# Expert results gathered into their own buffers and summed by GpSimd and VectorE; block rows loaded seven blocks ahead

## The chip, the cores and the metric

The kernel runs on one core of one Trainium2 chip. The time is that of one execution on the device in microseconds (us), as the median of repeated runs. The engines are TensorE (PE in the rows; PEld its weight loads), VectorE (DVE), ScalarE (ACT), GpSimd (POOL) and SyncE (SP). DMAs are issued from the queues of SP, ScalarE and GpSimd, and all are carried by the core's 16 DMA engines.

## The reference

There are 1354 rows of 256 values. One attention layer is followed by a mixture of 8 experts of which each row takes its 2 best:

```python
x = x + softmax(q @ k.T / 16 + 2 * adj) @ v            # q, k, v from layernorm(x)
xf = layernorm(x)
probs = softmax(xf @ router_w + router_b)              # 8 experts
topk_p, topk_i = top_k(probs, 2)
h = xf @ w1[e] + b1[e]
gated = silu(h @ wg[e] + bg[e]) * (h @ wv[e] + bv[e])
y = gated @ w2[e] + b2[e]
out = x + sum over the 2 chosen experts of gate * y
```

Everything is float32.

## The kernel before

The rows are 11 tiles of 128 (`TILES` is 11; the last tile, number 10, has 74 rows). After the attention, `x1` in SBUF holds the residual of every row. While the attention runs, the products of `w1` with `wg` and `wv` are made on TensorE and stored in DRAM. GpSimd then scatters the normalised rows (`scatter`, L618), sorted by expert, into the DRAM buffer `expert_rows` (`xs`), each expert's part padded to whole blocks of 128 rows. There are at most `BLOCKS` = 29 blocks, whose order is that of the experts, 0 to 7; which expert a block has is read from a table at run time.

The expert stage is written out by hand as one in-order program per engine, `experts(s)` for step s, with semaphores between them. In step s:

- TensorE multiplies block s by the gate weights, transposes the rows of block s + 1 (`turn_rows`, L1280, which waits for `rows_in`), multiplies block s by the up weights, transposes the gated result of block s - 1 (L1338), and multiplies block s - 2 by the down weights (all products on L1304).
- ScalarE copies the transposed rows (`rows_hi`, L721), applies silu (L969), copies the transposed gated result, then issues two DMAs: the store of block s - 3's result to the DRAM buffer `expert_out` (`ys`, L980), which waits until the store before it has landed (`y_out`), and the load of the rows of block s + 3 into one of `ROWS` = 4 buffers `xblk` (`load_rows`, L945). In steps 1 and 2 it also casts the weights of expert 2 (`slot_hi`, `down_hi`).
- VectorE adds the biases (L1746, L1755), makes the low parts (L1357), the gated product (L1762), and the sum with the last bias (`ysum`, L1774).
- SP loads the weights of experts 3 to 7 and their biases (L459, L463, L472) as buffers come free. GpSimd makes the low parts of the weights (L679 to L692).

The end of GpSimd's program gathers the results. For each row, the smaller number of its two experts is choice 0, the larger choice 1. The loop runs over the 11 tiles for choice 0, then over the 11 tiles for choice 1. A gather waits until as many blocks have been stored as `needs[k, t]` says (a table made at run time from the routing), and a gather of choice 1 also waits for the same tile's gather of choice 0. It is an indirect DMA that adds into `x1`:

```python
pool.indirect_dma_start(
    out=x1[:n, t, :], out_offset=None, in_=ys,
    in_offset=bass.IndirectOffsetOnAxis(ap=ypos_i[:n, t, k:k + 1], axis=0),
    compute_op=ALU.add).then_inc(gathered[t][k], 16)
```

SP stores the output in four DMAs: tiles 0 to 3, 4 to 7 and 8 to 9 (L543), and tile 10 (L546), each when the choice 1 gathers of its tiles have landed. It ends when these stores and all 29 block stores have landed.

Of the kernel before, what the change touches and what calls it, by code (L numbers as in the profile page):

```python
# [5 lines left out]
P = 128  # L6
ALU = mybir.AluOpType
# [40 lines left out]
def attention_then_top2_experts(  # L48
# [4 lines left out]

    N, D = x.shape
    E, _, H = w1.shape
    TOPK = 2
    TILES = -(-N // P)
# [3 lines left out]
    BLOCKS = (TOPK * N + E - 1 + E * (P - 1)) // P  # L61
# [11 lines left out]
    B_AT = [sum(B_SIZES[:i]) for i in range(3)]  # L73
    B_SIZE = sum(B_SIZES)
    B_SLOTS = 3
    ROWS, YSUMS = 4, 3
    VW = D + 2
    CHUNKS = [(c, min(BANK, N - c)) for c in range(0, N, BANK)]
    PER = BANK // P
    GROUPS = [(g, min(PER, TILES - g)) for g in range(0, TILES, PER)]  # L80

    FIRST = 2
    ROW = D + E

    FACTORS = [(0, 2 * PER), (2 * PER, TILES - 2 * PER)]
# [2 lines left out]
    def width(t):  # L88
        return LAST if t == TILES - 1 else P
# [4 lines left out]
    with ExitStack() as ctx:  # L94
        def sem(name):
            return ctx.enter_context(nc.semaphore(name))
# [23 lines left out]
        x1 = keep.place("x1", [P, TILES, D])  # L120
# [56 lines left out]
        ypos_i = keep.place("ypos_i", [P, TILES, TOPK], I32)  # L177
# [78 lines left out]
        moe = Area(moe_at, comb_free)  # L256
# [2 lines left out]
        gated = moe.place("gated", [P, 2, H])  # L259
        silu = moe.place("silu", [P, H])  # L260
        gT = [[moe.place(f"gT{i}_{s}", [P, KH, P], F32R) for s in ("hi", "lo")] for i in range(2)]
        ysum = moe.place("ysum", [P, YSUMS, D])

        ps = ctx.enter_context(nc.psum_tensor("ps", [P, 8, BANK], F32))
# [17 lines left out]
        ys = nc.dram_tensor("expert_out", [BLOCKS * P, D], F32, kind="Internal").ap()  # L282
# [28 lines left out]
        mix_mm, mix_sum, inv_done = sem("mix_mm"), sem("mix_sum"), sem("inv_done")  # L311
# [18 lines left out]
        y_mm, y_sum, y_out = sem("y_mm"), sem("y_sum"), sem("y_out")  # L330
        gate_max, gate_exp, gate_inv, gate_done = sem("gate_max"), sem("gate_exp"), sem("gate_inv"), sem("gate_done")
        gate_kept = sem("gate_kept")
        gathered = [[sem(f"gathered{t}_{k}") for k in range(TOPK)] for t in range(TILES)]
        result_out = sem("result_out")
        pool_passed, ys_cleared = sem("pool_passed"), sem("ys_cleared")

        def r32(ap):
# [49 lines left out]
        def _(sp):  # L387
# [149 lines left out]
                load_down(e)  # L537
                load_bias(e)

            for t0, t1 in ((0, 4), (4, 8), (8, TILES - 1)):  # L540
                for t in range(t0, t1):
                    sp.wait_ge(gathered[t][1], 16)
                sp.dma_start(out[t0 * P:t1 * P, :].rearrange("(t p) d -> p t d", p=P), x1[:, t0:t1, :]  # L543
                             ).then_inc(result_out, 16)
            sp.wait_ge(gathered[TILES - 1][1], 16)
            sp.dma_start(out[span(TILES - 1, LAST), :], x1[:LAST, TILES - 1, :]).then_inc(result_out, 16)  # L546
            sp.wait_ge(result_out, 64)
            sp.wait_ge(y_out, 16 * BLOCKS)
# [2 lines left out]
        def _(pool):  # L551
            G = nc.gpsimd
# [148 lines left out]
                product_lo(e)  # L701
                down_lo(e)

            pool.wait_ge(mix_sum, TILES)
            for k in range(TOPK):
                for t in range(TILES):
                    n = width(t)
                    done = pool.value_load(needs[0:1, k, t:t + 1], min_val=1, max_val=BLOCKS)
                    pool.wait_ge(y_out, 16 * done)
                    pool.sem_inc(pool_passed)  # L710
                    if k == 1:
                        pool.wait_ge(gathered[t][0], 16)
                    pool.indirect_dma_start(  # L713
                        out=x1[:n, t, :], out_offset=None, in_=ys,
                        in_offset=bass.IndirectOffsetOnAxis(ap=ypos_i[:n, t, k:k + 1], axis=0),
                        compute_op=ALU.add).then_inc(gathered[t][k], 16)

        @block.scalar
        def _(act):
# [221 lines left out]
            def load_rows(b):  # L941
                if b >= ROWS:
                    act.wait_ge(bT_mm, b - ROWS + 1)
                row = act.value_load(at(block_row[0:1, :], b), min_val=0, max_val=E * REGION - P)
                act.dma_start(xblk[:, b % ROWS, :], xs[bass.ds(row, P), :]).then_inc(rows_in[b % ROWS], 16)  # L945
# [16 lines left out]
            def experts(s):  # L962
                if s + 1 < BLOCKS:
                    rows_hi(s + 1)
                if 0 <= s < BLOCKS:
                    act.wait_ge(g_sum, s + 1)
                    if s >= 1:
                        act.wait_ge(gated_done, s)
                    nc.scalar.activation(silu[:, :], ps[:, BANK_G[s % 2], :], ACT.Silu).then_inc(silu_done, 1)  # L969
                if 0 <= s - 1 < BLOCKS:  # L970
                    act.wait_ge(gT_mm, s)
                    if s >= 3:
                        act.wait_ge(y_mm, s - 2)
                    copy(gT[(s - 1) % 2][0][:, :, :], by_k(ps[:, BANK_GT[(s - 1) % 2], :], KH)).then_inc(gT_hi, 1)
                if 0 <= s - 3 < BLOCKS:
                    b = s - 3
                    act.wait_ge(y_sum, b + 1)
                    if b > 0:
                        act.wait_ge(y_out, 16 * b)
                    act.dma_start(ys[span(b, P), :], ysum[:, b % YSUMS, :]).then_inc(y_out, 16)  # L980
                if s + 3 < BLOCKS:
                    load_rows(s + 3)
                if s == 1:
                    slot_hi(2)
                if s == 2:
                    down_hi(2)
# [366 lines left out]
        def _(dve):  # L1353
# [422 lines left out]
            for s in range(BLOCKS + 2):  # L1776
                experts(s)

# [1 line left out]
_INS = ["x", "adj", "L0_gnn_Wq", "L0_gnn_bq", "L0_gnn_Wk", "L0_gnn_bk", "L0_gnn_Wv", "L0_gnn_bv",  # L1780
        "L0_ffn_router_w", "L0_ffn_router_b", "L0_ffn_w1", "L0_ffn_b1", "L0_ffn_wg", "L0_ffn_bg",
# [18 lines left out]
```

## Time and profile before

| | before |
|---|---|
| timed runs, median of 3 | 426.5 us (425.34 to 427.04) |
| the profiled execution's own time | 422.78 us |
| its span, first to last instruction | 420.8 us |
| TensorE busy | 385.2 us, 92% |
| VectorE busy | 308.9 us, 73% |
| GpSimd busy | 272.1 us, 65% |
| ScalarE busy | 181.4 us, 43% |
| mean granted TensorE clock | 0.974 of full |
| DMA moved | 90.00 MB, mean 214 GB/s |

The profile is one execution. Times in its rows are microseconds from the start of the span; an arrow in brackets tells how long an engine sat idle before an instruction and what ended that. Busy GpSimd time on a DMA row is the making of the DMA's descriptors; the data move afterwards. The chain is followed back from the last instruction: each piece is released by the one before it.

### The profile page before, as it was taken

The page shows a single profiled execution, that of the slowest core. Times are in us where ns is not written, and L with a number is a line of the kernel's source. Part 1 is how long each engine was busy: PE and PEld are TensorE (multiplying, and loading weights), DVE is VectorE, ACT ScalarE, POOL GpSimd, SP SyncE. Part 2 cuts the span into 40 slices and gives each one's busy share as a digit, 9 for nine tenths or more (in the row PEclk, how much of TensorE's full clock was granted, in tenths as well). Part 3 has the DMA queues.
Part 4 walks back from the last instruction along what each step waited for, and adds up shares of the span by engine and source line. Part 5 has one row for each costly group of instructions (what it writes and reads, how often), then busy time and mean ns, then how long its engine had stood idle before and what let it go on. Part 6 is the DMA issues. An engine that isn't in the chain of part 4 may idle for free.

```text
span 420.8 us, 8223 instructions
## 1 busy us (share of the span) xinstructions
PE 385.2 (92%) x2273; PEld 332.0 (79%) x2273; DVE 308.9 (73%) x779; ACT 181.4 (43%) x333; POOL 272.1 (65%) x281
## 2 busy tenths in 40 slices
PE   1899989999999999999999796999999999999970
PEld 1788869879889889899788574788888788888860
DVE  4786887978789778888797992677766667777740
ACT  1375584463653654554553351643333233333310
POOL 3743949977386596596687651795997732445781
PEclk9899999999999999999999896999999999999996
DMA  6971569868879789788669955747776622445573
GB/s 209 299 280 53 171 226 324 271 199 275 259 229 303 240 249 326 219 253 284 215 215 353 351 184 189 233 142 263 266 261 205 233 67 65 91 89 102 93 179 90
DMA packets 57285, 90.00 MB, mean 214 GB/s; under 512 B 5430, under 2 KB 38286, under 8 KB 56220
## 3 DMA queue, kind: packets, MB, share of 16 engines
q1 hardware_dynamic: 43060, 75.70, 55.0%
q0 software_dynamic: 5408, 5.65, 6.9%
q10 hardware_dynamic: 8776, 8.14, 6.5%
q8 instruction: 21, 0.34, 0.3%
q14 instruction: 20, 0.16, 0.1%
HBM read 56.25 MB, written 33.22 MB: 213 GB/s over the span
## 4 chain that ended last, share of the span: by engine, by line
PE 71%; DVE 10%; DMA 8%; issue 4%; POOL 2%; ACT 1%; POOLq 1%; ACTq 1%; DVEq 0%
PE ps L995 26%; PE ps L1304 24%; PE ps L1199 6%; DMA xblk<-expert_rows 5%; PE ps L1201 3%; DVE acc L1416 3%; PE ps L1338 3%; PE ps L1147 2%; PE ps L1280 2%; PE ps L1049 1%; DMA expert_rows<-xn_all,posi_all 1%; DMA x<-in_x 1%; POOL expert_rows L618 1%; PE ps L1157 1%; DMA expert_out<-ysum 1%
## 5 line engine op out<-in xcount | busy, mean ns | idle before, releaser
L592 POOL TENSOR_TENSOR lo<-raw,hi 128x512 fp32r<-128x512 f32 x62 | 80.8, 1333 | 53.0 <-DVE acc L1416 48.6
L1304 PE MATMUL ps<-weights,bT_hi 128*128 x232 | 72.8, 395 | 0.0
L713 POOL DMA_INDIRECT x<-expert_out,ypos_i x22 | 35.6, 1620 | 36.0 <-DMA expert_out<-ysum 32.6
L995 PE MATMUL ps<-hi,w1T_lo 128*128 128x512 f32 x128 | 53.8, 421 | 1.1 <-DVE w1T_lo L1357 1.0
L995 PE MATMUL ps<-hi,w1T_hi 128*128 128x512 f32 x128 | 51.6, 403 | 0.0
L995 PE MATMUL ps<-lo,w1T_hi 128*128 128x512 f32 x128 | 51.6, 403 | 0.0
L1304 PEld LDWEIGHTS ps<-weights,bT_hi 128*128 128x128 f32 x232 | 43.7, 188 | 7.7
L1304 PE MATMUL ps<-weights,bT_lo 128*128 x116 | 48.5, 418 | 0.3 <-issue 0.3
L1199 PE MATMUL ps<-v,pT_hi 128*128 128x256 f32 (+3 forms) x242 | 44.9, 286 | 0.7 <-DVE pT_lo L1357 0.7
L1416 DVE SCALAR_TENSOR_TENSOR acc<-raw,b1T,acc 128x512 f32<-128x512 f32 x48 | 42.0, 876 | 1.4
L1746 DVE TENSOR_TENSOR ps<-ps,bias 128x512 f32<-128x512 f32 x29 | 20.3, 699 | 30.8 <-PE ps L1304 24.7
L1304 PE MATMUL ps<-weights,gT_hi 128*128 x232 | 42.5, 281 | 0.0
L721 ACT ACTIVATE bT_hi<-ps 128x256 fp32r<-128x256 f32 x29 | 11.2, 384 | 69.1 <-PE ps L1280 66.6
L721 ACT ACTIVATE ring<-ps 128x512 f32<-128x512 f32 x28 | 16.7, 595 | 50.2 <-PE ps L995 47.2
L1199 PEld LDWEIGHTS ps<-v,pT_hi 128*128 128x128 f32 (+3 forms) x242 | 36.8, 186 | 0.9 <-DVE pT_lo L1357 0.9
L1304 PE MATMUL ps<-weights,gT_lo 128*128 x116 | 35.0, 302 | 1.6 <-DVE ysum L1774 1.6
L1304 PEld LDWEIGHTS ps<-weights,gT_hi 128*128 128x128 f32 x232 | 35.6, 189 | 0.0
L1201 PE MATMUL ps<-v,pT_lo 128*128 128x256 f32 (+3 forms) x121 | 34.2, 282 | 0.0
L682 POOL TENSOR_TENSOR weights<-landed,weights 128x2048 fp32r<-128x2048 f32 x7 | 32.3, 4610 | 2.8 <-ACT weights L721 2.4
L618 POOL DMA_INDIRECT expert_rows<-xn_all,posi_all x22 | 24.8, 1125 | 9.6 <-issue 4.5
L1357 DVE TENSOR_TENSOR pT_lo<-ps,pT_hi 128x512 fp32r<-128x512 f32 (+5 forms) x44 | 20.3, 502 | 14.2 <-ACT pT_hi L721 14.2
L721 ACT ACTIVATE hi<-raw 128x2048 fp32r<-128x2048 f32 x16 | 30.4, 1899 | 0.0
(221 smaller groups left out, 961.1 us busy)
## 6 DMA issues: line engine op xcount, KB each, us to landing
expert_rows<-zeros SPq DMA_DIRECT2D x11, 1056.0 KB, 11.0
raw<-in_L_ffn_wg SPq DMA_DIRECT2D x8, 1024.0 KB, 6.6
raw<-in_L_ffn_wv SPq DMA_DIRECT2D x8, 1024.0 KB, 7.1
products<-ring SPq DMA_DIRECT2D x28, 256.0 KB, 5.4
landed<-products SPq DMA_DIRECT2D x7, 1024.0 KB, 7.4
adj_sb<-in_adj SPq DMA_DIRECT2D x10, 677.0 KB
bias<-biases SPq DMA_DIRECT2D x8, 640.0 KB, 5.7
w1raw<-in_L_ffn_w SPq DMA_DIRECT2D x8, 512.0 KB
```

Of the source, the lines that this page charges most:

```text
L592: G.tensor_tensor(lo[j % RAWS][:, k, :], raw[j % RAWS][:, k, :], r32(hi[j % HIS][:, k, :]), ALU.subtract).then_inc(m_lo, 1)
L618: pool.indirect_dma_start(out=xs, out_offset=bass.IndirectOffsetOnAxis(ap=posi_all[:n, t, k:k + 1], axis=0), in_=xn2_all[:n, t, :], in_off ...
L682: G.tensor_tensor(weights[:, e % SLOTS, AT_LO:AT_LO + C_SIZE], landed[:, e % SLOTS, AT_LO:AT_LO + C_SIZE], r32(weights[:, e % SLOTS, AT_HI ...
L713: pool.indirect_dma_start(out=x1[:n, t, :], out_offset=None, in_=ys, in_offset=bass.IndirectOffsetOnAxis(ap=ypos_i[:n, t, k:k + 1], axis=0 ...
L721: return nc.scalar.activation(o, i, ACT.Copy)
L995: last = nc.tensor.matmul(o, a, b, start=begins and n == 0, stop=ends and n == len(m) - 1)
L1199: nc.tensor.matmul(ps[:n, MIX, 0:D], pT[0][:w, k, :n], v[:w, k, i, :], start=k == 0 and i == 1, stop=False)
L1201: last = nc.tensor.matmul(ps[:n, MIX, 0:D], pT[1][:w, k, :n], v[:w, k, 0, :], start=False, stop=k == TILES - 1)
L1304: last = nc.tensor.matmul(o, stationary[i][:, k, :], part(e, ats[j] + k * width, width), start=n == 0, stop=n == len(m) - 1)
L1357: return V.tensor_tensor(o, a, b, ALU.subtract)
L1416: V.scalar_tensor_tensor(acc[j % ACCS][:, :], buf[:, k, :], b1T[:, e * KH + k:e * KH + k + 1], first_row[:, :] if k == 0 else acc[j % ACCS ...
L1746: V.tensor_tensor(ps[:, BANK_G[s % 2], :], ps[:, BANK_G[s % 2], :], bias_part(e_gu, 0), ALU.add).then_inc(g_sum, 1)
```

## The change

Three things change. The rows of the blocks get 8 buffers instead of 4; ScalarE loads two blocks' rows in each of steps 0 to 3 (blocks 3 to 10), and from step 4 on those of block s + 7. The gathers no longer add: each writes its 128 x 256 values into a buffer of its own, `picked`, of 11 x 2 x 256 values per partition, and a gather of choice 1 waits for none of choice 0. The sums are made by engines: GpSimd adds all 11 tiles of choice 0 (`add_first`, three gathers behind the gather of that tile) and, behind its last gather, choice 1 of tiles 0 to 7 (`add_second`; `ON_POOL` is 8); VectorE adds choice 1 of tiles 8 to 10 (`add_last`) behind its last expert step. SP's output stores are the same four, and wait for these sums.

```diff
--- before.py
+++ after.py
@@ -73,13 +73,15 @@
     B_AT = [sum(B_SIZES[:i]) for i in range(3)]
     B_SIZE = sum(B_SIZES)
     B_SLOTS = 3
-    ROWS, YSUMS = 4, 3
+    ROWS, YSUMS = 8, 3
+    AHEAD = ROWS - 1
     VW = D + 2
     CHUNKS = [(c, min(BANK, N - c)) for c in range(0, N, BANK)]
     PER = BANK // P
     GROUPS = [(g, min(PER, TILES - g)) for g in range(0, TILES, PER)]
 
     FIRST = 2
+    ON_POOL = TILES - 3
     ROW = D + E
 
     FACTORS = [(0, 2 * PER), (2 * PER, TILES - 2 * PER)]
@@ -259,6 +261,7 @@
         gated = moe.place("gated", [P, 2, H])
         silu = moe.place("silu", [P, H])
         gT = [[moe.place(f"gT{i}_{s}", [P, KH, P], F32R) for s in ("hi", "lo")] for i in range(2)]
+        picked = moe.place("picked", [P, TILES, TOPK, D])
         ysum = moe.place("ysum", [P, YSUMS, D])
 
         ps = ctx.enter_context(nc.psum_tensor("ps", [P, 8, BANK], F32))
@@ -330,8 +333,10 @@
         y_mm, y_sum, y_out = sem("y_mm"), sem("y_sum"), sem("y_out")
         gate_max, gate_exp, gate_inv, gate_done = sem("gate_max"), sem("gate_exp"), sem("gate_inv"), sem("gate_done")
         gate_kept = sem("gate_kept")
-        gathered = [[sem(f"gathered{t}_{k}") for k in range(TOPK)] for t in range(TILES)]
-        result_out = sem("result_out")
+        first_in = [sem(f"first_in{i}") for i in range(4)]
+        second_in = [sem(f"second_in{t}") for t in range(TILES)]
+        first_added, second_added, last_added, result_out = (
+            sem("first_added"), sem("second_added"), sem("last_added"), sem("result_out"))
         pool_passed, ys_cleared = sem("pool_passed"), sem("ys_cleared")
 
         def r32(ap):
@@ -537,12 +542,14 @@
                 load_down(e)
                 load_bias(e)
 
-            for t0, t1 in ((0, 4), (4, 8), (8, TILES - 1)):
-                for t in range(t0, t1):
-                    sp.wait_ge(gathered[t][1], 16)
+            for t0, t1 in ((0, 4), (4, ON_POOL), (ON_POOL, TILES - 1)):
+                if t1 <= ON_POOL:
+                    sp.wait_ge(second_added, t1)
+                else:
+                    sp.wait_ge(last_added, t1 - ON_POOL)
                 sp.dma_start(out[t0 * P:t1 * P, :].rearrange("(t p) d -> p t d", p=P), x1[:, t0:t1, :]
                              ).then_inc(result_out, 16)
-            sp.wait_ge(gathered[TILES - 1][1], 16)
+            sp.wait_ge(last_added, TILES - ON_POOL)
             sp.dma_start(out[span(TILES - 1, LAST), :], x1[:LAST, TILES - 1, :]).then_inc(result_out, 16)
             sp.wait_ge(result_out, 64)
             sp.wait_ge(y_out, 16 * BLOCKS)
@@ -701,19 +708,34 @@
                 product_lo(e)
                 down_lo(e)
 
-            pool.wait_ge(mix_sum, TILES)
+            def add_first(t):
+                n = width(t)
+                pool.wait_ge(first_in[t % 4], 16 * (t // 4 + 1))
+                pool.wait_ge(mix_sum, TILES)
+                G.tensor_tensor(x1[:n, t, :], x1[:n, t, :], picked[:n, t, 0, :], ALU.add).then_inc(first_added, 1)
+
+            def add_second(t):
+                n = width(t)
+                pool.wait_ge(second_in[t], 16)
+                pool.wait_ge(first_added, t + 1)
+                G.tensor_tensor(x1[:n, t, :], x1[:n, t, :], picked[:n, t, 1, :], ALU.add).then_inc(second_added, 1)
+
             for k in range(TOPK):
                 for t in range(TILES):
+                    if k == 0 and t >= 3:
+                        add_first(t - 3)
+                    if k == 1 and t < 3:
+                        add_first(TILES - 3 + t)
                     n = width(t)
                     done = pool.value_load(needs[0:1, k, t:t + 1], min_val=1, max_val=BLOCKS)
                     pool.wait_ge(y_out, 16 * done)
                     pool.sem_inc(pool_passed)
-                    if k == 1:
-                        pool.wait_ge(gathered[t][0], 16)
                     pool.indirect_dma_start(
-                        out=x1[:n, t, :], out_offset=None, in_=ys,
-                        in_offset=bass.IndirectOffsetOnAxis(ap=ypos_i[:n, t, k:k + 1], axis=0),
-                        compute_op=ALU.add).then_inc(gathered[t][k], 16)
+                        out=picked[:n, t, k, :], out_offset=None, in_=ys,
+                        in_offset=bass.IndirectOffsetOnAxis(ap=ypos_i[:n, t, k:k + 1], axis=0)
+                        ).then_inc(second_in[t] if k else first_in[t % 4], 16)
+            for t in range(ON_POOL):
+                add_second(t)
 
         @block.scalar
         def _(act):
@@ -978,8 +1000,11 @@
                     if b > 0:
                         act.wait_ge(y_out, 16 * b)
                     act.dma_start(ys[span(b, P), :], ysum[:, b % YSUMS, :]).then_inc(y_out, 16)
-                if s + 3 < BLOCKS:
-                    load_rows(s + 3)
+                if s < 4:
+                    load_rows(2 * s + 3)
+                    load_rows(2 * s + 4)
+                elif s + AHEAD < BLOCKS:
+                    load_rows(s + AHEAD)
                 if s == 1:
                     slot_hi(2)
                 if s == 2:
@@ -1776,6 +1801,15 @@
             for s in range(BLOCKS + 2):
                 experts(s)
 
+            def add_last(t):
+                n = width(t)
+                dve.wait_ge(second_in[t], 16)
+                dve.wait_ge(first_added, t + 1)
+                V.tensor_tensor(x1[:n, t, :], x1[:n, t, :], picked[:n, t, 1, :], ALU.add).then_inc(last_added, 1)
+
+            for t in range(ON_POOL, TILES):
+                add_last(t)
+
 # ---- launch: one core; inputs and outputs as the reference has them ----
 _INS = ["x", "adj", "L0_gnn_Wq", "L0_gnn_bq", "L0_gnn_Wk", "L0_gnn_bk", "L0_gnn_Wv", "L0_gnn_bv",
         "L0_ffn_router_w", "L0_ffn_router_b", "L0_ffn_w1", "L0_ffn_b1", "L0_ffn_wg", "L0_ffn_bg",
```

## Rows read from the trace of the kernel before

**Rows 1.** The page's chain: share of the span by engine.

```profile
PE 71%; DVE 10%; DMA 8%; issue 4%; POOL 2%; ACT 1%; POOLq 1%; ACTq 1%; DVEq 0%
```

**Rows 2.** Busy time by stretch: length, engines (instructions), clock, DMA share, GB/s.

```profile
305.00:341.50 36.50, 35.12 (x213) 29.75 (x212) 24.74 (x49) 10.86 (x21) 29.00 (x12) 1.00 0.63 214
341.50:390.00 48.50, 48.50 (x301) 42.34 (x300) 35.18 (x70) 15.83 (x30) 17.82 (x11) 1.00 0.40 82
...
418.00:420.00 2.00, 0.00 (x0) 0.00 (x0) 0.00 (x0) 0.00 (x0) 0.00 (x0) 0.50 0.13 38
```

**Rows 3.** Timeline of TensorE, transposes of rows: start, length, what.

```profile
310.00 0.38 PE L1280 MATMUL ps<-ident,xblk 128*128 128x128 f32 x2
...
341.48 0.38 PE L1280 MATMUL ps<-ident,xblk 128*128 128x128 f32 x2
...
346.35 0.38 PE L1280 MATMUL ps<-ident,xblk 128*128 128x128 f32 x2
```

**Rows 4.** The chain in order of time, several stretches: start, length, what.

```profile
249.34 5.31 DMA expert_rows<-xn_all,posi_all
...
273.24 2.82 PE ps L1304 x18
...
307.44 0.34 ACTq L980
...
308.49 6.93 DMA xblk<-expert_rows
...
331.29 5.09 DMA xblk<-expert_rows
...
402.26 3.22 DMA expert_out<-ysum
```

**Rows 5.** Timeline of GpSimd, gathers: start, length, what, idle before.

```profile
390.14 1.57 POOL L713 DMA_INDIRECT x<-expert_out,ypos_i  x1 [1.23 <-DMA expert_out<-ysum]
...
396.31 1.55 POOL L713 DMA_INDIRECT x<-expert_out,ypos_i  x1 [0.89 <-DMA expert_out<-ysum]
...
409.30 2.30 POOL L713 DMA_INDIRECT x<-expert_out,ypos_i  x1 [0.30 <-issue]
```

**Rows 6.** Timeline of SP's queue, end of the span.

```profile
400.63 12.39 SPq L543 DMA_DIRECT2D out<-x  x3
417.24 0.30 SPq L546 DMA_DIRECT2D out<-x  x1
```

**Rows 7.** Timeline of VectorE, its last instruction.

```profile
409.27 0.48 DVE L1774 SCALAR_TENSOR_TENSOR ysum<-bias,gate_col,ps 128x256 f32<-128x256 f32 x1 [2.21 <-PE ps L1304]
```

**Rows 8.** Timeline of ScalarE and its queue, three stretches.

```profile
270.66 1.92 ACT L721 ACTIVATE weights<-landed 128x2048 fp32r<-128x2048 f32 x1 [0.65 <-issue]
272.48 0.37 ACT L721 ACTIVATE bT_hi<-ps 128x256 fp32r<-128x256 f32 x1
...
316.81 0.38 ACT L721 ACTIVATE bT_hi<-ps 128x256 fp32r<-128x256 f32 x1 [3.96 <-PE ps L1280]
...
392.49 0.34 ACTq L980 DMA_DIRECT2D expert_out<-ysum  x1
```

**Rows 9.** Timeline of GpSimd, scatters: one of 128 rows, the last of 74.

```profile
241.13 0.96 POOL L618 DMA_INDIRECT expert_rows<-xn_all,posi_all  x1 [0.30 <-issue]
...
249.34 1.35 POOL L618 DMA_INDIRECT expert_rows<-xn_all,posi_all  x1 [0.30 <-issue]
```

**Rows 10.** GpSimd's DMA queue, 0 to 300 and 300 to 420.8: packets, MB, share.

```profile
q0 software_dynamic: 1312, 2.87, 2.8%
...
q0 software_dynamic: 4096, 2.78, 16.9%
```

**Rows 11.** Waits from 285 on: us in total, times, longest.

```profile
POOL x L713 <- DMA expert_out<-ysum: 32.6, 11, 11.2
```

**Rows 12.** GpSimd's additions of 256 columns: ns minimum/median/maximum, first and last start.

```profile
L589 POOL TENSOR_TENSOR x<-x,bv_row x11: 731/736/930, 56.4 to 201.2; 128x256 f32<-128x256 f32 x10, 74x256 f32<-74x256 f32 x1
```

**Rows 13.** One line of VectorE, 512 columns: ns minimum/median/maximum, first and last start.

```profile
L1416 DVE SCALAR_TENSOR_TENSOR acc<-raw,b1T,acc x48: 741/752/1672, 25.4 to 243.3; 128x512 f32<-128x512 f32 x48
```

## The prediction

> **What bounds the kernel now.** I read the page's chain first, then busy time by stage, then the instructions of the two stretches that the change touches. The chain is 71% TensorE [rows 1]: what is neither on it nor a wait of it is free. In the expert stage TensorE is busy for 48.5 of 48.5 us from 341.5 to 390, and for 35.1 of 36.5 from 305 to 341.5 [rows 2]; it takes one block per 4.87 us (341.48 to 346.35 [rows 3]). So two places can pay: the holes before 341.5, and what follows TensorE's last blocks.
>
> The holes: the transposes of the blocks' rows (L1280) start at 310.00 and, six blocks on, at 341.48. That is 31.48 us where 6 x 4.87 = 29.22 would do, 2.26 too much [rows 3]. The chain names what they wait for: row loads that take 6.93 to 5.09 us (three such pieces, the first and the last shown), issued about one and a half blocks ahead of their transpose [rows 4].
>
> The end: GpSimd issues 22 gathers. The last eight follow each other every 1.86 us, from 396.31 to 409.30; the last one takes 2.30 and ends at 411.6, and its data have landed when SP issues the last store at 417.24 [rows 5, 6]. VectorE is done at 409.27 + 0.48 = 409.75 [rows 7]. In the tail GpSimd's descriptor work and the last gather's landing set the end, not the experts.
>
> Which blocks a gather needs follows from the inputs: the routing gives the experts 303, 174, 168, 331, 203, 197, 906 and 426 rows, so 26 of 29 blocks are real, and the second gathers of tiles 0 to 10 wait for 23, 23, 23, 24, 24, 24, 25, 25, 25, 26, 26 blocks.
>
> **Rows loaded seven ahead.** A load issued 7 blocks (34 us) ahead cannot be late by 6.93. This removes up to 2.26 us; not all may come back, as ScalarE waits ahead of each store of a block's result for the store before, and its copies of the transposed rows stand behind that. Such a late copy starts at 316.81 [rows 8], and VectorE's part follows some 0.8 us later, at 317.6. Without the hole TensorE would want it 0.22 + 1.40 + 0.44 + 1.2 us after transposes at 314.9 (12 of the 18 matmuls in 2.82 us are the short ones, 1.2 us [rows 4]), at 318.1: 0.5 us of room. I take 2.2 as regained; bounds 2.26, and 0.5 if a later store sets the pace.
> The four loads added in steps 0 to 3 cost ScalarE's queue at most 1.05 us each (store issued at 307.44, load at 308.49 [rows 4]). In step 1 this stands in front of a cast of 1.92 us at 270.66 and of the copy of rows at 272.48 [rows 8]. The latter is wanted at 273.24 + 1.2 = 274.4 and ready at 273.3: 1.1 us of room, so a cost between 0 and 0.3, taken as 0. GpSimd's subtraction for expert 2, which waits for the cast, starts 1 us later; expert 2 is read from block 5 on, over 10 us later. SP's queue keeps its order, and ScalarE has nothing to load in the last steps.
>
> **Plain gathers.** No plain gather is in the trace. The nearest row is the plain scatter of such rows: 0.96 us of GpSimd for 128 rows and 1.35 for the 74 of the last tile, against 1.55 and 2.30 for the adding gather [rows 9, 5]. The last scatter landed 5.31 us after its start [rows 4], the last adding gather 417.24 - 409.30 = 7.94 [rows 5, 6]. DMA time agrees: GpSimd's queue took 2.8% of 300 us for 2.87 MB, mostly scatters, and 16.9% of 120.8 us for 2.78 MB of adding gathers, 2.4 times as much [rows 10]. Bounds for 128 rows: 0.96 (like the scatter) and 1.55 (nothing saved). I take 1.0, and 1.35 for the last, as what tells the two rows apart is the add; the gap of 0.30 us between two gathers stays.
>
> With 1.0 the tail waits for blocks. In old times: tiles 3 to 5 go at 396.3 and end by 400.2, before block 25 is out (stored at 392.49 + 4.87 = 397.4 and usable 3.8 later, as 392.49 is to 396.31 [rows 8, 5]); tiles 6 to 8 end by 405.2; block 26 lands at 402.26 + 3.22 = 405.48 [rows 4]. Tile 9 goes then, tile 10 at 406.9, and issuing ends at 408.25 instead of 411.6. The last gather lands at 406.9 + 5.3 = 412.2 instead of 417.24.
>
> **The additions.** GpSimd does 19, VectorE 3. The 11 first ones stand between gathers, where GpSimd idled for 32.6 us behind block stores [rows 11]; the last three of them fit between 388 and 394.4, ahead of tile 3's gather. They cost nothing; without that idleness they would cost 0.78 each. An addition of 128x256 took 0.736 us, once 0.93 [rows 12]; with its start I take 0.78. The eight second additions of tiles 0 to 7 come behind the last gather with nothing over them: 8 x 0.78 = 6.2, 408.25 to 414.5. VectorE's three cost about 0.48 each [rows 7] and end at 412.7, hidden.
>
> **The stores.** SP stores tiles 0 to 3, 4 to 7, 8 to 9 and 10, in this order; before, the third was issued until 413.0 (400.63 + 12.39) and the fourth from 417.24 [rows 6]. Now the first goes after GpSimd's fourth addition (411.4), the second at 414.5, the other two right behind it, at 414.95 and 415.35. The fourth, 74 KB, alone moved at a DMA share of 0.13, two of sixteen engines, until 420.0 [rows 2]: 37 KB on each in 2 us, 19 KB per us, begun 0.76 us after its issue and with 0.8 us behind it. Now those two engines carry 32 + 16 + 37 = 85 KB in a row: 4.25 us at 20 KB per us. End: 414.5 + 0.76 + 4.25 + 0.8 = 420.3 in old times, against 420.8. The tail yields 0.5 us alone: additions and bunched stores eat what the gathers save.
>
> The Trainium skill (DMA: Bandwidth & Descriptors, Why a DMA increments its semaphore by 16 and not by 1) says that a DMA is spread over the largest number up to 16 that divides its outer dimension. By that rule 74 rows go over 2 engines; the trace agrees, with its share of 0.13.
>
> **Sum.** 420.8 - 2.2 (holes) - 0.5 (tail) - 0.1 (blocks' stores landing sooner beside lighter gathers) = 418.0 us of span. The profiled execution took 422.78, 1.98 more than its span; the timed median is 426.5. I take the difference, 2.8, from the median: 423.7.
>
> **Rivals.**
> A larger gain (0.13). The median is 3.7 us above the profiled execution. If that is waiting for rows, loads seven ahead remove it too: a gain of 4.3 to 5.7, 420.8 to 422.2. For it: these loads vary by 1.8 us within three [rows 4]. Against: nothing shows where the 3.7 lie.
>
> The gather stays dear (0.14), the case on the other side. At 1.55 us per plain gather the tail stays GpSimd's, with two additions (1.7 us) in it as well: tile 0 at 390.14 [rows 5], ten steps of 1.85 and 1.7, the last from 410.3 to 412.6, additions to 418.9. That is 4.4 later than in my sum: a span of 422.4, 1.6 slower than before, 428.1. It decides from 1.2 us per gather upwards and is even with before at about 1.4. Against it: the scatter's 0.96. For it: direction and indexed side differ. With additions at 0.93 its upper half passes the bound of 0.5%.
>
> The holes stay (0.12). The late load is only the first of two waits, and ScalarE behind the blocks' stores is the next. Gain 0.5 to 1: 425.5 to 426.0. Against: the chain names the loads.
>
> Additions collide (0.14). VectorE's and GpSimd's additions overlap from 410 to 413. VectorE's operation with two inputs in SBUF takes 741 ns at least and 1672 at most, in a stage where GpSimd works on SBUF too [rows 13]. At 0.93 per GpSimd addition (+1.2) and with up to 0.9 for blocked ones, 2.1 of 2.8 us go: 425.8.
> The Trainium skill (SBUF — State Buffer, Who interferes with whom) has a rule that speaks so: a VectorE instruction with two SBUF inputs and a GpSimd one that reads SBUF share a port as an exclusive lock, and the second waits in full. By that rule each of VectorE's three may hold GpSimd up once; the spread in rows 13 agrees.
>
> **Chances.** My forecast, a gain of 2.1 to 4.3, has 0.47. Under 0.5%, 2.1 us, a change can't be told from none. Faster is 0.47 + 0.13 = 0.60; same is 0.12 + 0.14 + half of 0.14 = 0.33; slower 0.07. The range from 421.0 to 427.0 holds the forecast, the two small gains, most of the large one and the milder part of the dear gather.
>
> **What would show it.** L1280 at an even 4.87 us with no wait for rows after the first; gathers of 1.0 us; a last gather that lands some 5.3 us after its start; eight additions in 6.2 us ahead of the second store; three stores within 1 us, and two engines busy at the end. I am wrong if gathers stay at 1.55, if L1280 still slips by 2 us, or if additions take over 0.9.

## The result, and the profile after

The changed kernel is faster: 421.44 us median of 4 runs (420.68 to 422.08) against 426.77 for the kernel before, a ratio of 0.9871 with a 95% interval of 0.9825 to 0.9916. Timed again on another occasion, 12 runs against 35 of before, it was 420.23 against 424.32, a ratio of 0.9918 (0.9886 to 0.9950). Some executions fall into a slower state (9 of those 35 of before), and every ratio here is taken from the others alone, which is why 0.9918 is nearer to 1 than the two medians are. By the ratios the gain is some 3.5 to 5.5 us where the forecast was 2.8.

The lengths of the two profiled executions do not show it: 421.91 us with a span of 420.2, where before had 422.78 and 420.8. They have to be cut into parts. The chain of the changed kernel's page, by engine, answers to [rows 1]: TensorE has gained 5 points, DMA has lost 4.

```profile
PE 76%; DVE 11%; issue 4%; DMA 4%; POOL 2%; ACT 1%; DVEq 0%; ACTq 0%; POOLq 0%
```

The stretches that answer to [rows 2], busy time by engine of the changed kernel, with the two stretches moved by 2.0 us as everything is later in this execution. TensorE's 1.4 us of holes are gone. The last line is the end, where again two of sixteen engines are busy (DMA share 0.12).

```profile
307.00:343.50 36.50, 36.50 (x223) 31.65 (x222) 25.75 (x53) 10.83 (x23) 29.92 (x13) 1.00 0.63 211
343.50:392.00 48.50, 48.50 (x301) 42.41 (x300) 35.26 (x71) 15.83 (x31) 17.84 (x20) 1.00 0.26 77
418.00:419.00 1.00, 0.00 (x0) 0.00 (x0) 0.00 (x0) 0.00 (x0) 0.00 (x0) 0.50 0.12 41
```

The transposes of rows, TensorE's timeline, as in [rows 3]: 337.00 - 307.81 = 29.19 for six blocks, where 31.48 were needed. One step of 5.10 is left, behind it 4.88 again.

```profile
307.81 0.38 PE L1305 MATMUL ps<-ident,xblk 128*128 128x128 f32 x2
...
337.00 0.38 PE L1305 MATMUL ps<-ident,xblk 128*128 128x128 f32 x2
342.10 0.38 PE L1305 MATMUL ps<-ident,xblk 128*128 128x128 f32 x2
346.98 0.38 PE L1305 MATMUL ps<-ident,xblk 128*128 128x128 f32 x2
```

GpSimd's timeline at the end, as in [rows 5]. A gather takes 0.95 us instead of 1.55, the last one 1.35 instead of 2.30. The last two have waited 0.63 and 0.38, more than the 0.30 of gathers that follow each other at once, and the last wait ended with the store of a block: the blocks set the pace. The eight additions take 5.68 us, 0.71 each.

```profile
392.28 0.98 POOL L733 DMA_INDIRECT picked<-expert_out,ypos_i  x1 [4.17 <-DMA expert_out<-ysum]
...
405.26 0.95 POOL L733 DMA_INDIRECT picked<-expert_out,ypos_i  x1 [0.63 <-issue]
406.60 1.35 POOL L733 DMA_INDIRECT picked<-expert_out,ypos_i  x1 [0.38 <-DMA expert_out<-ysum]
407.97 5.68 POOL L721 TENSOR_TENSOR x<-x,picked 128x256 f32<-128x256 f32 x8
```

GpSimd's DMA queue from 300 to the end, as the second line of [rows 10]: a third of the packets and half the share of DMA time, for the same bytes.

```profile
q0 software_dynamic: 1312, 2.78, 8.5%
```

VectorE's timeline behind [rows 7], and the lengths of its three additions (ns, minimum/median/maximum). They take 4.29 us together, and the first takes 3.09 by itself. VectorE ends at 414.28, behind GpSimd's 413.65.

```profile
409.59 0.48 DVE L1799 SCALAR_TENSOR_TENSOR ysum<-bias,gate_col,ps 128x256 f32<-128x256 f32 x1 [2.22 <-PE ps L1329]
409.99 4.29 DVE L1808 TENSOR_TENSOR x<-x,picked 128x256 f32<-128x256 f32 x3
```

```profile
L1808 DVE TENSOR_TENSOR x<-x,picked x3: 407/940/3092, 410.0 to 413.9; 128x256 f32<-128x256 f32 x2, 74x256 f32<-74x256 f32 x1
```

SP's stores, as in [rows 6]: three from 410.78 to 414.62, the last at 414.67, where it was 417.24. It occupies the queue for 0.96 us instead of 0.30.

```profile
410.78 3.84 SPq L550 DMA_DIRECT2D out<-x  x3
414.67 0.96 SPq L553 DMA_DIRECT2D out<-x  x1
```

### The profile page after: what moved, and what is told of

It is laid out like the page before. It is cut to its first block, busy times and chain, and to the rows that moved or that the text cites. A ratio compares the mean times of both kernels' runs of the same rounds, so it can differ in the third digit from the quotient of the medians.

```text
span 420.2 us, 8262 instructions
## 1 busy us (share of the span) xinstructions
PE 385.5 (92%) x2273; PEld 333.6 (79%) x2273; DVE 312.1 (74%) x782; ACT 180.8 (43%) x333; POOL 272.4 (65%) x300
## 4 chain that ended last, share of the span: by engine, by line
PE 76%; DVE 11%; issue 4%; DMA 4%; POOL 2%; ACT 1%; DVEq 0%; ACTq 0%; POOLq 0%
PE ps L1329 29%; PE ps L1020 27%; PE ps L1224 6%; PE ps L1226 3%; PE ps L1363 3%; DVE acc L1441 3%; PE ps L1172 2%; PE ps L1305 2%; DMA expert_rows<-xn_all,posi_all 1%; PE ps L1074 1%; DMA x<-in_x 1%; DVE x L1808 1%; POOL expert_rows L625 1%; PE ps L1182 1%; DVE stats L1400 1%
## 5 line engine op out<-in xcount | busy, mean ns | idle before, releaser
L733 POOL DMA_INDIRECT picked<-expert_out,ypos_i x22 | 22.1, 1003 | 35.1 <-DMA expert_out<-ysum 32.1
L743 ACT ACTIVATE ring<-ps 128x512 f32<-128x512 f32 x28 | 16.7, 595 | 48.5 <-PE ps L1020 45.9
L625 POOL DMA_INDIRECT expert_rows<-xn_all,posi_all x22 | 24.8, 1125 | 9.5 <-issue 4.5
```

The lines of the kernel that those rows point to most:

```text
L625: pool.indirect_dma_start(out=xs, out_offset=bass.IndirectOffsetOnAxis(ap=posi_all[:n, t, k:k + 1], axis=0), in_=xn2_all[:n, t, :], in_off ...
L733: pool.indirect_dma_start(out=picked[:n, t, k, :], out_offset=None, in_=ys, in_offset=bass.IndirectOffsetOnAxis(ap=ypos_i[:n, t, k:k + 1], ...
L743: return nc.scalar.activation(o, i, ACT.Copy)
```

## The experiments

All kernels are cut into the same three parts by one row each, that of the transposes of rows, with the start of the first and of the last of them. Of the kernel before, profiled a second time, and of the changed one, profiled a second time:

```profile
L1280 PE MATMUL ps<-ident,xblk x58: 269/272/476, 257.0 to 396.3; 128*128 128x128 f32 x58
```

```profile
L1305 PE MATMUL ps<-ident,xblk x58: 270/271/473, 256.5 to 392.5; 128*128 128x128 f32 x58
```

"Start" is the first number, "stage" the difference, "tail" what is left of the span behind the second. (The expectations of the later kernels count the tail from the first transpose of the last pair, 0.3 us more.)

```
kernel                                 start  stage  tail   span   median of runs   ratio to before (95%)
before, first profile                  256.8  138.6  25.4   420.8
before, second profile                 257.0  139.3  25.1   421.4  423.94 of 12     1.0012 (0.9965 to 1.0059)
changed, first profile                 259.3  136.4  24.5   420.2  421.44 of 4      0.9871 (0.9825 to 0.9916)
changed, second profile                256.5  136.0  24.5   417.0  420.23 of 12     0.9918 (0.9886 to 0.9950)
loads ahead only                       258.7  136.7  26.0   421.4  423.02 of 12     0.9975 (0.9936 to 1.0013)
loads ahead only, second profile       260.8  136.9  27.4   425.1  427.04, one run
plain gathers and sums only            259.0  138.4  24.6   422.0  423.07 of 12     0.9981 (0.9943 to 1.0018)
changed, gathers add again             255.6  136.9  29.9   422.4  426.41 of 10     1.0040 (0.9998 to 1.0081)
changed, second sums all on VectorE    258.5  135.5  23.8   417.8  419.56, one run
changed, second sums all on GpSimd     255.7  136.7  24.3   416.7  418.43, one run
changed, last store in two             257.1  135.3  23.2   415.6  417.35, one run
changed, last gathers of 128 rows      258.9  135.6  24.3   418.8  420.48, one run
sums inside VectorE's last steps       256.7  136.6  21.5   414.8  418.25 of 6      0.9859 (0.9805 to 0.9912)
the same, wide gather, store in two    257.3  136.4  19.6   413.3  415.26 of 6      0.9818 (0.9756 to 0.9881)
```

**The kernel before, and the changed one, once more.** No edit.

> The kernel before, once more, for a second profile and for what the measurement tells of no change. Expected: ratio 1.00 within 0.005. If the first profiled execution (422.78, 3.7 under the median) was an exception at its start, this one has its first row transpose (L1280) 2 to 4 us after 256.80; if the timed runs lose more to late rows (the rival of the larger gain), the transposes from the first to the last take more than the 138.5 us of the first profile, up to 142.

> The changed kernel, once more. Expected: faster than before by 1.0 to 1.5%, with transposes of rows over 136.3 us from the first to the last as in its first profile, an end 24.5 us behind the last, and a start that may differ by 2 us either way.

The start lies anywhere from 255.6 to 260.8, in kernels old and new, though nothing ahead of it was changed. That is more than the whole gain, and it is why the two first profiles differ by 0.6 us only: the changed kernel happened to start 2.5 us later. The granted clock does not explain it: in the first profile of before it was 0.93 over the first 25 us and 0.97 from 200 to 250, in that of the changed kernel 1.00 in both stretches, and yet the latter starts later. What does is open. Stage and tail of these two kernels repeat within 0.7 us. Neither condition of the expectation for before came true: its second profile starts at 257.0, so the first was no exception there, and its stage is 139.3, far from 142, so late rows did not cost the timed runs more than the profiled ones as far as the second profile tells.

The two stages of the changed kernel, 136.4 and 136.0, are alike by chance: two differences of about 1 us cancel. The first is the granted clock at the first step, from the first transpose of rows to the next block's: 6.98 us in the first profile of before, 7.23 in the first of the changed kernel, but 5.89 in its second one. TensorE had waited 3.6 to 4.3 us for rows just ahead of it, and its clock stands at the lower of the two levels (1.2 GHz, half of 2.4) for a part of the step. The rows below, busy time over the step in this order, have a mean clock of 0.60, 0.58 and 0.73, which is 5.6, 6.1 and 3.2 us at half:

```profile
256.80:263.78 6.98, 6.98 (x20) 5.52 (x21) 2.58 (x8) 0.99 (x2) 2.85 (x2) 0.60 0.80 262
259.29:266.52 7.23, 7.23 (x20) 5.70 (x21) 2.58 (x8) 0.98 (x2) 3.08 (x2) 0.58 0.82 274
256.54:262.43 5.89, 5.89 (x21) 4.74 (x22) 2.58 (x8) 0.98 (x2) 1.75 (x1) 0.73 0.77 242
```

This step is short (5.7 to 5.9 us) also in the second sums all on VectorE, in the last store in two, in the wide gather and in the sums inside VectorE's steps, and 6.7 to 7.2 in the nine others, so the stages of these five look some 1.2 us better than the rest's for no doing of the kernels.

The second difference is what the loads crammed into the first steps cost. The four steps behind the first take 17.0 us in all three profiles that load three blocks ahead, and 17.0 to 17.9, 17.5 on the mean, in the eleven that load seven ahead: 17.0 in the first profile of the changed kernel, 17.9 in its second. (In the second profile of loads only, 17.9 too, 0.7 us of it is a wait for rows.) In the second profile of the changed kernel the two loads of step 1 stand in front of ScalarE's cast of weights, which waits 2.17 us where it waited 0.65 [rows 8]; the copy of the rows stands behind the cast, and TensorE idles 0.69 us until VectorE has made the low part of that copy:

```profile
269.64 1.39 ACTq L967 DMA_DIRECT2D xblk<-expert_rows  x2
271.07 1.92 ACT L743 ACTIVATE weights<-landed 128x2048 fp32r<-128x2048 f32 x1 [2.17 <-issue]
272.89 0.36 ACT L743 ACTIVATE bT_hi<-ps 128x256 fp32r<-128x256 f32 x1
273.29 0.42 DVE L1382 TENSOR_TENSOR bT_lo<-ps,bT_hi 128x256 fp32r<-128x256 f32 x1 [1.77 <-ACT bT_hi L743]
273.98 0.49 PE L1329 MATMUL ps<-weights,bT_lo 128*128 x1 [0.69 <-issue]
```

From there to the last block's transpose, where the holes were, the three profiles with loads three ahead take 114.2 to 115.3 us and the eleven others 111.9 to 112.4, one of them 113.0.

**Each half of the change by itself.** Loads only (its semaphores of the first gathers are shared as well, which the lines below leave out):

```diff
-    ROWS, YSUMS = 4, 3
+    ROWS, YSUMS = 8, 3
...
-                if s + 3 < BLOCKS:
-                    load_rows(s + 3)
+                if s < 4:
+                    load_rows(2 * s + 3)
+                    load_rows(2 * s + 4)
+                elif s + AHEAD < BLOCKS:
+                    load_rows(s + AHEAD)
```

> Only the loads: eight buffers of rows and loads seven blocks ahead, the gathers still add into the residual. Only the semaphores of the first gathers are shared by pairs. If the forecast's sum is right: 2.2 us faster than before (0.5%), with 136.3 us of transposes and the old tail, 25.5 us behind the last transpose. If the timed runs lose more to late rows: 4 to 5 us faster.

> Only the loads seven ahead, once more, for a second profile. Its first one had a tail of 26.4 us behind the last row transpose, 0.7 to 0.9 more than the kernel before. If ScalarE's or GpSimd's queue gives back part of what the holes yield, the tail is 26.4 again; if that was chance, 25.6. The transposes take 136.3 us or up to 0.7 less in both.

Sums only is the changed kernel with the reverse of this diff.

> Only the gathers and sums: four buffers of rows, loaded three ahead as before, but plain gathers and additions on GpSimd and VectorE. If the forecast's sum is right: 0.5 to 0.9 us faster than before (0.1 to 0.2%), with the holes in the row transposes still there. If the tail is what pays in the timed runs: 3 us or more faster.

The stage is shorter with the loads (136.7 and 136.9) and not without them (138.4), and the tail is shorter with the plain gathers (24.6): each half does its own part. Neither is told from no change by its timed ratio, 0.9975 and 0.9981. But the ratios do settle what each is not: the intervals reach down to 0.9936 and 0.9943, gains of 2.7 and 2.4 us, so neither the 4 to 5 us that the loads would have brought if waiting for rows were the 3.7 us of the larger gain's rival, nor 3 us from the tail alone. The loads alone give back some of what they gain: tails of 26.0 and 27.4, longer than before's 25.1 and 25.4. GpSimd's timelines show why a tail that GpSimd sets is sensitive. The last eight gathers still follow each other every 1.86 us, so whatever delays the first of them delays the end. In the first profile of loads only that one goes at 396.70, 1.3 us behind the last transpose of rows (395.4), where before had 0.9 and 0.7, and the last goes 14.3 behind instead of 13.9 and 13.6:

```profile
396.70 1.55 POOL L715 DMA_INDIRECT x<-expert_out,ypos_i  x1 [1.59 <-DMA expert_out<-ysum]
...
409.69 2.30 POOL L715 DMA_INDIRECT x<-expert_out,ypos_i  x1 [0.30 <-issue]
```

In the second profile it is worse. All eleven follow one another from the first second-choice gather on, which goes late, at 395.55, and the last goes at 414.11, 16.4 us behind the last transpose (397.7):

```profile
395.55 1.57 POOL L715 DMA_INDIRECT x<-expert_out,ypos_i  x1 [5.14 <-DMA expert_out<-ysum]
...
414.11 2.30 POOL L715 DMA_INDIRECT x<-expert_out,ypos_i  x1 [0.30 <-issue]
```

Ahead of these late gathers VectorE's timeline has a pause that no wait explains, of 2.95 us in the first profile and 2.53 in the second. The blocks' sums stand behind it, and with them the stores for which the gathers wait; that the pause is what delays them was not tried:

```profile
392.41 0.70 DVE L1751 TENSOR_TENSOR ps<-ps,bias 128x512 f32<-128x512 f32 x1 [2.95 <-issue]
```

```profile
394.72 0.70 DVE L1751 TENSOR_TENSOR ps<-ps,bias 128x512 f32<-128x512 f32 x1 [2.53 <-issue]
```

**The dear gather.** The changed kernel with the add put back into the gathers:

```diff
+            G.memset(picked[:, :, :, :], 0.0).then_inc(zeros_set, 1)
+            pool.wait_ge(zeros_set, 6)
...
-                        in_offset=bass.IndirectOffsetOnAxis(ap=ypos_i[:n, t, k:k + 1], axis=0)
+                        in_offset=bass.IndirectOffsetOnAxis(ap=ypos_i[:n, t, k:k + 1], axis=0),
+                        compute_op=ALU.add
```

> The changed kernel with one thing put back: the gathers add again, into the gather buffers, which GpSimd first clears while it is idle ahead of the first gather. This isolates what the add costs in the gather. Expected by the forecast's rival of the dear gather: 1.55 us of GpSimd per gather, the eight last additions begin 4.4 us later than in the changed kernel (seen from the last row transpose), the end is some 4 us later, about as slow as before. If the gathers' cost hardly matters: no change from the changed kernel.

GpSimd's timeline of this kernel:

```profile
405.99 1.55 POOL L735 DMA_INDIRECT picked<-expert_out,ypos_i  x1 [0.30 <-issue]
407.85 2.31 POOL L735 DMA_INDIRECT picked<-expert_out,ypos_i  x1 [0.30 <-issue]
409.23 6.57 POOL L721 TENSOR_TENSOR x<-x,picked 128x256 f32<-128x256 f32 x8
```

The gathers are back at 1.55 and 2.31 us, the tail grows by 5.4 us to 29.9, and the ratio is 1.0040: the add in the gather alone decides between a gain and none. The rival on the other side was priced at 4.4 us for this, and the additions do begin 4.5 us later (16.7 us behind the last transpose of rows, where it was 12.3). The other 0.9 us it did not have: the eight additions now take 6.57 us in place of 5.68, and one of VectorE's three takes 5.36 beside them. So its mechanism was real and its price a little low; its condition, a plain gather of 1.55 us, did not hold.

**Who adds.** All eleven second sums on VectorE behind its steps, then all on GpSimd (`add_last`, or `add_second`, for every tile; SP waits for that counter alone):

```diff
-            for t in range(ON_POOL, TILES):
+            for t in range(TILES):
                 add_last(t)
```

> All eleven second additions on VectorE behind its last expert step, none on GpSimd behind the last gather. If GpSimd's additions were what held VectorE's first one for 3.1 us: each takes 0.41 us here, all end 4.6 us behind the last expert step, and the end is 0 to 0.5 us earlier than in the changed kernel. If something else held it, the first again takes 3 us.

```profile
L1803 DVE TENSOR_TENSOR x<-x,picked x11: 410/421/423, 408.3 to 411.6; 128x256 f32<-128x256 f32 x10, 74x256 f32<-74x256 f32 x1
```

With GpSimd not adding, none of VectorE's additions takes over 0.42 us (the line's maximum is 423 ns). So it was GpSimd's additions that held the first one, for 3.1 us in all. The tail is 0.7 shorter, by one profile.

> All eleven second additions on GpSimd, none on VectorE. Expected: 0.71 us each, 7.8 us in all behind the last gather, so the last store goes 1.5 us later than in the changed kernel and the end is 1 to 1.5 us later. If VectorE's additions held GpSimd's up, each is shorter than 0.71.

```profile
404.57 7.55 POOL L718 TENSOR_TENSOR x<-x,picked 128x256 f32<-128x256 f32 x11
```

```profile
407.39 4.45 SPq L547 DMA_DIRECT2D out<-x  x3
412.14 0.30 SPq L550 DMA_DIRECT2D out<-x  x1
```

The expectation was wrong. GpSimd's eleven additions take 7.55 us and the last store goes 0.8 us later than in the changed kernel (412.14 - 392.4 = 19.7 us behind the last transpose of rows, against 411.39 - 392.5 = 18.9 in the second profile of the changed one), and yet the tail is no longer: 24.3. The store that comes later finds the queue emptier and takes 0.30 us in it, not 0.96. Here, with both the additions and the stores bunched, moving the additions yielded nothing; that the emptier queue made up for the later store is the likely reading, and was not tried by itself.

**The last tile's two engines.** The store of 74 rows in two, and in another kernel the last gathers over 128 rows:

```diff
-            sp.dma_start(out[span(TILES - 1, LAST), :], x1[:LAST, TILES - 1, :]).then_inc(result_out, 16)
-            sp.wait_ge(result_out, 64)
+            for r0, r1 in ((0, 64), (64, LAST)):
+                sp.dma_start(out[(TILES - 1) * P + r0:(TILES - 1) * P + r1, :], x1[r0:r1, TILES - 1, :]
+                             ).then_inc(result_out, 16)
+            sp.wait_ge(result_out, 80)
```

```diff
-                    n = width(t)
+                    n = P
                     done = pool.value_load(needs[0:1, k, t:t + 1], min_val=1, max_val=BLOCKS)
```

> The changed kernel with its last store, 74 rows, as two stores of 64 and 10 rows. The forecast takes 4.25 us for the last three stores because two DMA engines carry the 74 rows alone. If so, the 64 rows spread over more engines and the end comes some 1.5 us earlier behind the last row transpose: 23.3 instead of 24.8 us. If the number of engines does not matter, 24.8 or a little more, for the added store.

> The changed kernel with both gathers of the last tile made over 128 rows; the 54 surplus rows fetch row 0 and are not used. If the long landing of the last gather (5.1 us against 2.9) comes from its 74 rows, it costs GpSimd 0.96 instead of 1.35 us and lands 2.9 us after its start. The end moves by no more than 0.5 us, since GpSimd's and VectorE's additions end later than that landing anyway. If the long landing is that of any last gather, nothing changes.

```profile
403.87 0.96 POOL L733 DMA_INDIRECT picked<-expert_out,ypos_i  x1 [0.64 <-issue]
405.13 0.95 POOL L733 DMA_INDIRECT picked<-expert_out,ypos_i  x1 [0.30 <-DMA expert_out<-ysum]
```

The split store takes 1.3 us off the tail (24.5 to 23.2, one profile), the price of two engines at the end. A last gather of 128 rows costs 0.95 us instead of 1.35, and its kernel's gathers land between 2.7 and 3.0 us after their start, where the 74 rows took 5.1. The tail moves by 0.2 only, since the additions end later anyway. Fewer rows are slower here, as the rule of the Trainium skill cited in the forecast (DMA: Bandwidth & Descriptors) would have it: 74 has no divisor up to 16 above 2, while 64 and 128 have 16.

**Sums inside VectorE's last steps.** All eleven second sums are VectorE's, none GpSimd's; `add_last` is defined ahead of this loop.

```diff
             for s in range(BLOCKS + 2):
                 experts(s)
-            for t in range(ON_POOL, TILES):
-                add_last(t)
+                if s == BLOCKS - 1:
+                    add_last(0)
+                if s == BLOCKS:
+                    for t in range(1, 6):
+                        add_last(t)
+            for t in range(6, TILES):
+                add_last(t)
```

> The second additions all on VectorE and begun inside its last expert steps, where it waits for TensorE: tile 0 behind step 28, tiles 1 to 5 behind step 29, the others at the end; none on GpSimd. Expected: the last store is issued about 5.2 us after the last gather's start, 2.9 us earlier than in the changed kernel, and with the stores no longer bunched the end is 3 us earlier: 1.5% faster than before, 0.7% faster than the changed kernel. If additions in front of VectorE's last block sums delay the end through the last block stores, the gain is under 1 us.

VectorE's timeline of it: the additions fill the pauses around the last block's sum (407.17), and the very last one waits 0.67 us for the last gather, whose landing now sets the end.

```profile
404.87 1.76 DVE L1800 TENSOR_TENSOR x<-x,picked 128x256 f32<-128x256 f32 x5
407.17 0.48 DVE L1794 SCALAR_TENSOR_TENSOR ysum<-bias,gate_col,ps 128x256 f32<-128x256 f32 x1 [0.54 <-PE ps L1324]
407.56 1.43 DVE L1800 TENSOR_TENSOR x<-x,picked 128x256 f32<-128x256 f32 x4
409.66 0.42 DVE L1800 TENSOR_TENSOR x<-x,picked 74x256 f32<-74x256 f32 x1 [0.67 <-DMA picked<-expert_out,ypos_i]
```

The tail is 21.5, 3.0 less than in the changed kernel, as expected. With the wide gather and the split store in it as well:

> Additions spread over VectorE's last expert steps, as before, with the wide last gathers and the last store in two. Now the landing of the last gather is what VectorE's last addition waits for, so both count: the addition begins 1.5 to 2 us earlier (bounded by the four additions ahead of it), the last store takes 1 us less. Expected end 19.5 to 20.5 us behind the last row transpose, against 21.8 without them, and 2% faster than before. If neither matters, 21.8 us again.

```profile
406.37 3.40 SPq L547 DMA_DIRECT2D out<-x  x3
409.81 1.60 SPq L551 DMA_DIRECT2D out<-x  x2
```

The tail is 19.6, the ratio 0.9818 (0.9756 to 0.9881): 415.26 us median against 424.59. This version is faster than the kernel before. The changed kernel was not timed beside it; its tail is 4.9 us longer in both profiles, while its stages of 136.4 and 136.0 are like this one's 136.4.

## Why the prediction came out as it did

**Rows loaded ahead: 2.2 us, measured 2.8.** The stage took 138.6 and 139.3 us before, 136.4 and 136.0 after, so 2.75 on the mean. This near agreement is in part luck, as it is made of three terms. The holes gave back 2.8 us (114.5 and 115.25 us behind the first steps before, 112.1 and 112.0 after), in the first pair 2.4 and in the second 3.2, where the forecast held 2.26, read from one profile, for the most that they could give. The loads crammed into the first steps cost 0.0 and 0.9 us, for which the forecast allowed 0 to 0.3 and took 0: that term was mis-sized. The first step gave 0.4 us on the mean (7.0 and 6.9 before, 7.2 and 5.9 after), by the granted clock and not by the change; without it the stage's gain is some 2.4. No wait for rows is left in these two profiles behind the first block but one of 0.2. The doubt that ScalarE's late stores would take over came true once, in the step of 5.10 above, at 0.23 us.

**The tail: 0.5 and 0.1 us, measured 0.75.** 25.4 and 25.1 against 24.5 twice. Its terms: a gather at 1.0 us was 0.95, the last at 1.35 was 1.35, and landed 5.1 after its start (5.3 forecast). The forecast put the last gather's start 11.5 us behind the last transpose of rows (406.9 against the 395.4 of this section's count); it was 10.9 (406.60 - 395.7). The eight additions took 5.68 where 6.2 was forecast. So GpSimd ended 17.95 us behind the last transpose, 1.15 before the forecast's 19.1, while the tail of 24.5 is only 0.3 shorter than the forecast's 24.8: the rest went to VectorE's additions and to the stores. That the additions and the bunched stores would eat most of what the gathers saved was right, and splitting or spreading them showed how much: 1.3 us in the two engines, 3.0 in the additions and their bunching.

**VectorE's additions: the step that failed.** The forecast said that the three cost about 0.48 each, end at 412.7 in old times and are hidden. The first took 3.09 and the second profile gave 3.07; VectorE ended 0.6 us after GpSimd, and the last store, which waits for its third addition, went 0.4 us behind that (414.67). One of the forecast's own signs of being wrong, additions of over 0.9 us, was thus there for VectorE, though not for GpSimd. The rival of colliding additions had the mechanism but with the roles reversed: it let GpSimd be held up, by 2.1 us, while GpSimd's additions ran at 0.71 almost undisturbed (one of the eight took 0.89) and VectorE stood. The price was small because only 0.6 us of it lay beyond GpSimd's own end.
The port rule of the Trainium skill (SBUF — State Buffer, Who interferes with whom) agrees with these rows in that one engine waits in full; the kernel without GpSimd's additions, with its 423 ns at most, agrees too. In length the rows differ: by the forecast's reading of that rule each addition would be held up once, by one addition of the other engine (0.71 us), and the first waited nearly four times as long.

**The sum.** Stage and tail together give 3.5 us where 2.8 was forecast, some 3.1 without the 0.4 of the granted clock; the timed gains by the ratios are 5.5 (3.6 to 7.5) and 3.5 (2.1 to 4.8). The second agrees with the parts; they lie just below the interval of the first, which is itself more than the forecast's 2.1 to 4.3 and what the rival of a larger gain had stated. What remains between them can't be settled: the start varies by 5 us over fourteen profiles, and runs without a profile don't tell where their time went. The rival of a larger gain rested on the 3.7 us by which the first profiled execution lay below the median. That these were rows is refuted as far as the runs reach: the second profile of before has only 0.7 more in the stage, and the loads by themselves gain 1.1 us (at most 2.7), not 4 to 5.

## What to carry to other kernels

Before an indirect DMA is asked to add as well, look at what its engine pays for each: here 1.55 us of GpSimd against 0.95, which made GpSimd the bound of the tail and was worth 5.4 us once put back. When work is taken off a tail, look next at what is bunched behind it: sums in the pauses of an idle engine, with full-width last gathers and a last transfer that no longer hangs on two DMA engines, took 4.9 us more off the tail than the change itself did. Compare stages, not spans, when the start of the program varies by more than the change, and look at the granted clock inside a stage before two of them are compared.

## What the runs showed of the hardware that was not expected

GpSimd's additions, issued back to back at 0.71 us, keep VectorE's addition with two inputs in SBUF out for as long as four or five of them: one of 0.42 us takes 3.07 to 3.82, in four of the six profiles that have both (the changed kernel, twice, sums only, and the last store in two). Behind gathers that add it takes 5.36. With a wide last gather it goes the other way: GpSimd's eight took 6.11 instead of 5.68 and none of VectorE's three over 0.94 (2.23 together instead of 4.29), so who waits depends on the moment.

VectorE pauses for 1.7 to 3.0 us with no visible wait, between 387 and 395 us, in four of the five profiles in which gathers add (2.17 in the second one of before, 2.95 and 2.53 with loads only, 1.69 in the changed kernel with adding gathers); in the nine with plain gathers no such pause of over 1.5 us stands there. It begins 0.8 to 1.8 us behind the end of the 74-row gather of choice 0. Why the adding gather should hold VectorE's instructions up was not tried, so the cause stays open.
